# Key and value placement of two attention blocks redistributed among ScalarE, VectorE and GpSimd

## The edit

Five things, in both blocks. ScalarE makes all eight key copies, and makes them ahead of the square root of the norm; the hand-placed load of the Sqrt table goes, and that of Exp moves from behind the query copies to right behind the root. VectorE adds the value bias in two plain operations into a new tensor `Vb`. GpSimd multiplies `Vb` by the 0/1 tensor `vmask` into `V`, in four operations, in place of clearing it. The output bias is added to X by VectorE and no more by GpSimd. The queries are projected into two banks in turn (PV and PV + 1, where PV + 1 is also the bank of the key projection) in place of the four banks of the transposes, and the scores of a tile wait for the query block of that tile alone.

```diff
+    Vb = RB[:, 14848:15872].rearrange("p (b t e) -> p b t e", b=B, t=4)
...
         @block.vector
...
             norm_vector(dve, k, nm, own)
-            dve.wait_ge(k_placed, H // 4)
-            for h in range(H // 4, H // 2):
-                dve.tensor_scalar(Kh[:, :, h, :], PS[:, KB, :].rearrange("p (b c) -> p b c", b=B), k.head8[:, h:h + 1],
-                                  masked_bk[:, h:h + 1], ALU.mult, ALU.add).then_inc(k_placed, 1)
             dve.wait_ge(bv_loaded, 16)
             dve.wait_ge(v_ready, B)
-            dve.wait_ge(v_cleared, 1)
-            for u in range(2):
-                for a in range(2):
-                    rows, cols = slice(C * a, C * a + C), slice(8 * (2 * u + a), 8 * (2 * u + a) + 8)
-                    bias = bv[rows, :].rearrange("p (t e) -> p t e", t=4)[:, :, cols]
-                    dve.tensor_tensor(V[rows, :, :, u, cols], v_ps[rows, :, :, cols], over(bias, 1, B),
-                                      ALU.add).then_inc(v_placed, 1)
+            for h in range(2):
+                half = slice(h * B // 2, (h + 1) * B // 2)
+                dve.tensor_tensor(Vb[:, half].rearrange("p b t e -> p b (t e)"),
+                                  v_ps[:, half].rearrange("p b t e -> p b (t e)"), over(bv, 1, B // 2),
+                                  ALU.add).then_inc(v_biased, 1)
+            dve.wait_ge(nm.xn_ready, NT)
+            dve.tensor_tensor(k.X[:], k.X[:], over(k.row(f"bo{n}"), 1, NT), ALU.add).then_inc(biased, 1)
...
         @block.scalar
         def _(act):
-            act.preload_act_table(ACT.Sqrt)
+            act.wait_ge(bk_masked, 1)
+            act.wait_ge(k_ready, 1)
+            for h in range(H // 2):
+                act.activation(Kh[:, :, h, :], PS[:, KB, :].rearrange("p (b c) -> p b c", b=B), ACT.Identity,
+                               bias=masked_bk[:, h:h + 1], scale=k.head8[:, h:h + 1]).then_inc(k_placed, 1)
             act.wait_ge(nm.var_ready, 1)
             act.activation(k.mom[:, 6, :], k.mom[:, 4, :], ACT.Sqrt, bias=k.eps[:, 0:1],
                            scale=1.0 / D).then_inc(nm.std_ready, 1)
-            act.wait_ge(bk_masked, 1)
-            act.wait_ge(k_ready, 1)
-            for h in range(H // 4):
-                act.activation(Kh[:, :, h, :], PS[:, KB, :].rearrange("p (b c) -> p b c", b=B), ACT.Identity,
-                               bias=masked_bk[:, h:h + 1], scale=k.head8[:, h:h + 1]).then_inc(k_placed, 1)
+            act.preload_act_table(ACT.Exp)
...
             def store_q(q):
                 act.wait_ge(q_ready, q + 1)
-                act.activation(QT[:, bass.ts(q, BLK)], PS[:, q, :], ACT.Identity,
+                act.activation(QT[:, bass.ts(q, BLK)], PS[:, PV + q % 2, :], ACT.Identity,
                                bias=k.col(f"bq{n}")).then_inc(q_stored, 1)
...
             store_q(NB - 1)
-            act.preload_act_table(ACT.Exp)
...
         @block.gpsimd
         def _(pool):
             k.clear_last(pool)
-            pool.memset(V, 0.0).then_inc(v_cleared, 1)
             pool.wait_ge(nm.xn_ready, NT)
-            pool.tensor_tensor(k.X[:], k.X[:], over(k.row(f"bo{n}"), 1, NT), ALU.add).then_inc(biased, 1)
+            for h in range(2):
+                half = slice(h * B // 2, (h + 1) * B // 2)
+                pool.wait_ge(v_biased, h + 1)
+                for u in range(2):
+                    m = over(over(k.vmask[:, u, :], 1, 4), 1, B // 2)
+                    pool.tensor_tensor(V[:, half, :, u, :], Vb[:, half], m, ALU.mult).then_inc(v_placed, 1)
...
             def make_q(q):
                 pe.wait_ge(nm.xt_ready, q + 1)
-                pe.matmul(PS[:, q, :], wq, k.XT[:, bass.ts(q, BLK)], start=True,
+                if q == 1:
+                    pe.wait_ge(k_placed, H // 2)
+                if q >= 2:
+                    pe.wait_ge(q_stored, q - 1)
+                pe.matmul(PS[:, PV + q % 2, :], wq, k.XT[:, bass.ts(q, BLK)], start=True,
                           stop=True).then_inc(q_ready, 1)
...
             def scores(t):
                 b = t // 2
-                pe.wait_ge(q_stored, NB if t else NB // 2)
+                pe.wait_ge(q_stored, t // TPB + 1)
```

More of the change, by code:

```diff
@@ L1162, in narrow_attention @@
     vec, gps, bv_loaded = s("vector"), s("gpsimd"), s("bv_loaded")
-    v_ready, v_cleared, v_placed, k_ready, k_placed = s("v_ready"), s("v_cleared"), s("v_placed"), s("k_ready"), s("k_placed")
+    v_ready, v_biased, v_placed, k_ready, k_placed = s("v_ready"), s("v_biased"), s("v_placed"), s("k_ready"), s("k_placed")
     bk_masked, q_ready, q_stored, biased = s("bk_masked"), s("q_ready"), s("q_stored"), s("biased")
```

## The computation

```python
q = (query @ Wq.T + bq).reshape(N, S, H, D).transpose(0, 2, 1, 3)     # H = 16, D = 8
k = (key @ Wk.T + bk).reshape(N, T, H, D).transpose(0, 2, 1, 3)       # T = 64
v = (value @ Wv.T + bv).reshape(N, T, H, D).transpose(0, 2, 1, 3)
scores = jnp.einsum('nhsd,nhtd->nhst', q, k) / np.sqrt(D)
scores = jnp.where(attn_mask == 0, -jnp.inf, scores)
attn = jax.nn.softmax(scores, axis=-1)
out = jnp.einsum('nhst,nhtd->nhsd', attn, v)
out = out.transpose(0, 2, 1, 3).reshape(N, S, E)
return out @ Wo.T + bo
```

## Baseline

| | |
|---|---|
| median of 3 runs | 1466.45 us (1463.12 to 1466.59) |
| the profiled execution's own time | 1463.12 us |
| its span in the trace | 1461.4 us |
| mean granted clock of TensorE | 0.956 |
| busy, share of span: PE / DVE / ACT / POOL | 90% / 73% / 63% / 62% |
| block of layer 1 begins, its first softmax maximum | 270.5 us, 282.98 us |
| block of layer 2 begins, its first softmax maximum | 629.8 us, 645.07 us |

### Profiler output for the unedited kernel

One profiled execution on the slowest core, in us unless ns is written; L12 is line 12 of the kernel. 1 busy time (PEld: TensorE's weight loads), 2 busy tenths in 40 slices (PEclk: granted clock), 3 DMA queues, 4 the chain that ended last, 5 costly groups with the idle time before them and its releaser, 6 DMA issues. The chain is left out here.

```text
span 1461.4 us, 23141 instructions
## 1 busy us (share of the span) xinstructions
PE 1311.1 (90%) x7572; PEld 999.5 (68%) x7572; DVE 1072.7 (73%) x2234; ACT 926.6 (63%) x1415; POOL 908.1 (62%) x690
## 2 busy tenths in 40 slices
PE   8789999897788887889869999998989699999998
PEld 7767787565465666746657787886366576878786
DVE  6635455797699999979767866776477688877765
ACT  4568888653787886657546665555657476655554
POOL 3168898400899999822037775665167487665665
PEclk9789999998999999899779999999999899999999
DMA  7021111000000000040033445433200254444442
GB/s 263 1 60 47 48 45 34 2 2 1 1 1 1 1 0 0 0 176 2 1 109 125 124 127 179 127 126 93 104 1 1 91 118 117 121 122 121 121 133 85
DMA packets 51576, 103.48 MB, mean 71 GB/s; under 512 B 6248, under 2 KB 10928, under 8 KB 49936
## 3 DMA queue, kind: packets, MB, share of 16 engines
q1 hardware_dynamic: 51472, 102.17, 23.1%
HBM read 99.99 MB, written 2.16 MB: 70 GB/s over the span
## 5 line engine op out<-in xcount | busy, mean ns | idle before, releaser
L1572 POOL TENSOR_TENSOR RA<-RW 128x1024 f32<-128x1024 f32 x128 | 246.7, 1965 | 88.3 <-ACT RW L1533 88.3
L900 ACT ACTIVATE PS<-PS 128x512 f32<-128x512 f32 (+1 forms) x260 | 151.1, 582 | 192.2 <-PE PS L680 191.4
L1007 POOL TENSOR_TENSOR l2f_hid_rest<-RW,l2f_hid_high 128x512 fp32r<-128x512 f32 x128 | 165.6, 1293 | 130.0 <-ACT l2f_hid_high L892 128.7
L1007 POOL TENSOR_TENSOR l3f_hid_rest<-RW,l3f_hid_high 128x512 fp32r<-128x512 f32 x132 | 170.9, 1298 | 89.4 <-ACT l3f_hid_high L892 85.7
L1007 POOL TENSOR_TENSOR l0f_hid_rest<-RW,l0f_hid_high 128x512 fp32r<-128x512 f32 x128 | 165.0, 1291 | 55.1 <-ACT l0f_hid_high L892 46.5
L960 DVE TENSOR_TENSOR RW<-RW,PS 128x512 f32<-128x512 f32 (+1 forms) x260 | 178.6, 687 | 10.4 <-ACT PS L900 1.5
L1603 PE MATMUL PS<-identf,RA 128*128 128x128 f32 x1024 | 139.9, 288 | 37.0 <-DVE RA L1494 32.6
L1603 PEld LDWEIGHTS PS<-identf,RA 128*128 128x128 f32 x1024 | 118.1, 147 | 72.7 <-DVE RA L1494 69.5
L1494 DVE SCALAR_TENSOR_TENSOR RA<-RA,RW,PS 128x1024 f32<-128x1024 f32 x128 | 157.0, 1277 | 11.0 <-ACT PS L1539 10.8
L1539 ACT ACTIVATE PS<-RA 128x1024 f32<-128x1024 f32 x128 | 130.0, 1026 | 54.2 <-DVE RA L1494 51.6
L960 DVE TENSOR_TENSOR RW<-RD,PS 128x512 f32<-128x512 f32 x128 | 88.0, 688 | 98.5 <-ACT PS L900 89.9
(11 more groups left out here) (386 smaller groups left out, 3309.7 us busy)
## 6 DMA issues: line engine op xcount, KB each, us to landing
RD<-l2f_kept SPq DMA_DIRECT2D x128, 256.0 KB, 3.6
RB<-l3f_kept SPq DMA_DIRECT2D x128, 256.0 KB, 3.7
RD<-l0f_kept SPq DMA_DIRECT2D x32, 256.0 KB, 3.2
RA<-in_w SPq DMA_DIRECT2D x2, 2048.0 KB, 11.2
RA<-in_wg SPq DMA_DIRECT2D x2, 1024.0 KB, 9.8
RA<-in_wu SPq DMA_DIRECT2D x2, 1024.0 KB, 11.8
RA<-in_wd SPq DMA_DIRECT2D x2, 1024.0 KB, 13.5
RC<-in_wg SPq DMA_DIRECT2D x1, 2048.0 KB, 8.0
```

What stands on the lines that cost most here:

```text
L900: act.activation(gate, gate, e.func, bias=st.bias).then_inc(e.acted, 1)
L1007: pool.tensor_tensor(rest, hid, high, ALU.subtract).then_inc(e.hidden_ready, 1)
L1572: pool.tensor_tensor(*pair_scores(r, h), ALU.add).then_inc(added, 1)
```

## A guess before measuring

A serial chain through VectorE, ScalarE and TensorE was taken to bound the opening of each narrow attention. Losses of 5.9 and 3.8 us, 9.7 in sum, on 1466.45 us gave 1476 us, range 1471.5 to 1480.

## On the chip

Slower: a run takes 0.70% more time than it did.

| | before | after |
|---|---|---|
| median | 1466.45 us (1461.93 to 1470.57) | 1475.35 us (1474.11 to 1477.10) |
| ratio, 95% interval | | 1.0070 (1.0055 to 1.0087) |
| span of the profiled execution | 1461.4 us | 1472.6 us |
| mean granted clock of TensorE | 0.956 | 0.949 |

The kernel became 0.7% slower. The two traces can be set side by side by landmarks on VectorE: the first instruction of each changed block, its first softmax maximum, and the first instruction of the next block's norm.

The account below looks back on a forecast made before the run.

Parts of the forecast that it names:

- The root: Opening of both changed blocks, ScalarE: root starts 6.2 us later in the first block and 3.8 us later in the second.
- those statistics: Second block: key projection is ready at 631.1 us because the statistics of 16 tiles take time there.
- The table load: ScalarE, both blocks: the root's table load, 1.28 us, formerly in idle time, now follows the key copies.
- the delay passes the tile loop whole: VectorE's nearly gapless tile loop: a delay of the first maximum is carried to the end of the block.
- took off 0.7 us: First block, last normalised tile to first maximum: with VectorE freed of copies TensorE alone sets it, 0.7 us shorter.
- a lower clock of TensorE: First block: TensorE, idle longer, may start at a lower clock and return about as much as the 0.7 us.
- 5.9: First block: total loss of 5.9 us.
- where 3.8 was: Second block: total loss of 3.8 us, the lateness of its root.
- ScalarE's order: Opening of both blocks: all eight key copies, 5.5 us, stand ahead of the root and move onto the path.
- the additions on VectorE and the masking on GpSimd: Openings: VectorE's additions fit while TensorE prepares first scores; GpSimd's four products end about when the first tile is shifted.

## Afterwards

### Why the prediction was right, and where its reason was too narrow

The forecast was 1476 us, slower; measured were 1475.35 us against 1466.45.

**The main cause.** The change gives ScalarE eight key copies in place of four, 5.47 us, and puts them ahead of the norm's square root, with the table load of the root (1.28 us) behind them. VectorE had its variance at 273.85 us and waited 7.89 us for the root before it could normalise a tile. The first softmax maximum, from which a loop of 68 us runs almost without gaps, came 19.34 us after the start of the first block where it had been 12.49, and 18.61 where it had been 15.25. That is 10.2 us, and the kernel with this one part of the change alone (eight copies on ScalarE ahead of the root, none on VectorE) took 1477.23 us against 1465.43, with first maxima at 19.38 and 18.73 us. The other parts of the change are not needed for the loss.

**The sizes.** The large terms held. The root was forecast 6.2 and 3.8 us late; it was 6.1 (8.56 for 2.45 us from the block's start) and 3.86 (8.12 for 4.26). The blocks differ because in layer 2 VectorE first needs 3.2 us for the statistics of 16 tiles, which covers a part of the copies. The prediction named those statistics as the reason for the time of the key projection, which does not wait for them: it ended 1.2 us from the start of the second block, and 1.8 from that of the first. The table load was forecast to stand behind the copies, and it did, from 280.12 to 281.40 us. That the delay passes the tile loop whole was right to 0.02 us. The Trainium skill, "ScalarE: Activation LUTs", section "What ACT_TABLE_LOAD costs", gives about 1283 ns for a load and about 1380 ns of drain on top of it. The trace agrees with the first number (1.28 us); the second does not show here, as the load began 0.02 us behind the last copy and the root 0.01 us behind the load. With the load placed ahead of the copies the root came 1.42 and 1.47 us earlier.

**The small terms, and some luck.** For the first block the prediction took off 0.7 us, as VectorE was freed of its key copies, and let a lower clock of TensorE return about as much. With the 6.2 us of the root that makes 6.2, but 5.9 was written down. Both terms were off.

VectorE was not what the first maximum waited for. In the kernel before it stood idle for TensorE ahead of it, 0.65 us in the first block and 1.62 in the second. What was gained lay elsewhere: from the start of the normalisation to the first query projection 2.47 us passed in both blocks, for 2.96 and 2.89 before, a gain of 0.49 and 0.42. With four copies on ScalarE ahead of the root and VectorE keeping its own four, it was 2.47 and 2.46 us as well, so the gain does not hang on VectorE. In the kernel before, ScalarE's key copies stood between the root and its copy of the first transposed bank, which started right behind them (275.88 and 636.94 us). In the first block TensorE's value projections, which ended at 275.25 us, may have held the transposes too.

The clock cost more than was forecast. In the first block TensorE had no matmul for 4.8 us and was then granted 0.50 of its clock for 4.6 us, which is 1.2 GHz of 2.4. From the first projection to the first maximum 7.68 us passed, for 6.45 before. With fillers put into the wait the clock was 1.00 and that stretch 6.45 us again: the wait costs 1.2 us a second time. In the second block TensorE was granted 0.50 through the first projection before the change too (2.08 us, and 1.94 after it), and the stretch took 7.47 and 7.39 us. The Trainium skill, "TensorE: Matmul & The Clock Gate", section "What's actually happening", has the clock set by how busy the engine has recently been; these rows agree (0.50 behind the wait, 1.00 behind the fillers).

So the first block lost 6.11 - 0.49 + 1.23 = 6.85 us, where 5.9 was forecast, and the second 3.86 - 0.42 - 0.08 = 3.36, where 3.8 was. The two errors take each other off in part, and the code ahead of the blocks alone varies by more than either from one execution to another (up to 8.6 us). That the sum came within 1 us of the measured time is partly luck.

**Where the reason was too narrow.** The prediction named ScalarE's order as what moves onto the path. Order and amount both count, and their costs do not simply add. With the order alone changed on the kernel before (ScalarE's four copies put ahead of the root, the root's table load between them and the root, VectorE keeping its four), the first maximum came 3.81 and 0.32 us later than before. With eight copies there in place of four it came another 3.1 us later in each block, for 2.7 us more of ScalarE's work. But with the root put first again and everything else as changed, the kernel took 1477.51 us, no better than with the whole change: the first block gained 1.9 us and the second lost 1.95, and the openings were still 10.3 us longer than before. The eight copies and the Exp load then delayed ScalarE's copy of the first transposed bank to 8.89 and 11.25 us from the blocks' start (5.39 and 7.12 before), and TensorE waited for that. Ahead of the root or behind it, the eight copies stand between the norm and the first scores, as ScalarE is needed on both sides.

**What hid the rest.** It was forecast that the additions on VectorE and the masking on GpSimd would fit. In the whole change they did: VectorE still waited 1.79 us behind them, and GpSimd's four products ended at 293.98 us, 0.7 us before the first tile was shifted (294.67), behind which TensorE makes the third tile's scores. That was no property of those parts. Put alone on the kernel before, where the root is on time and VectorE keeps its copies, they made the two blocks 4.7 us longer, since VectorE's additions came last before the first maximum and the third tile's scores waited for GpSimd's 6.99 us of masking.

**What stays open.** How large each part would be in a kernel with four copies on ScalarE and the value path moved was not measured. The two query banks were not tried by themselves. The loss of 1.95 us in the second block with the root first was read from its trace and not isolated, and so was the gain of 0.4 to 0.5 us ahead of the first projection.

### What to carry to other kernels

An engine that serves a serial chain at two places (here the root, and the copies out of PSUM) has no idle time to give in that stretch: count all its work up to its last service on the chain. With eight copies a change of order only moved the wait from one service to the other; with four, the order by itself still cost 4.1 us in the two blocks. Work that "fits" beside a late chain is measured against the lateness; test it again with the chain on time. When a wait of TensorE grows by several microseconds, look at the granted clock of the stretch behind it, and add what the same matmuls cost at the lower level.

### What the runs showed that I had not expected

- A pause of VectorE: in the kernel before, two tiny operations of the norm in the first changed block lasted 1.64 and 1.55 us, where they take 0.17 in the second block and in the whole change. They began while GpSimd cleared `V`, and ended within 0.05 us of its end. The same holds in the two other kernels that clear `V` (copies ahead of the root, with eight and with four), and in the five kernels that do not clear it there is no pause. In the second block the clearing ran beside VectorE's statistics, which took 3.18 us with it and without it. In the two kernels without the clearing whose root waits for no copies, the root came at 1.26 us for 2.45. So the change, by leaving out the clearing, also takes away a delay of 1.2 us, which the late root hides. Why these operations wait and the statistics do not, no run shows.

```profile
270.83 1.81 POOL L1301 MEMSET RB<- 128x2048 f32 x1 [4.66 <-POOLq L1123]
...
271.04 1.64 DVE L225 TENSOR_SCALAR mom<-mom 128x16 f32<-128x16 f32 x1
271.12 1.55 DVE L226 SCALAR_TENSOR_TENSOR mom<-mom 128x16 f32<-128x16 f32 x1
```

- GpSimd's product of 2048 elements in four pieces took 7.00 us, but not in equal parts: three pieces took 1.27 us each and the second 3.32, in both blocks of all five kernels that have it. The second piece began while VectorE added the output bias (2048 elements, 3.05 us, 287.35 to 290.40) and ended 1.1 us behind that addition. It looks as if the two operations held each other up; neither was measured without the other. If so, about 2 us of the 7.00 come from their coinciding (an estimate, 3.32 less 1.27).

```profile
286.98 1.28 POOL L1303 TENSOR_TENSOR RB<-RB,vmask 128x512 f32<-128x512 f32 x1 [18.43 <-DVE RB L1205]
288.21 3.32 POOL L1303 TENSOR_TENSOR RB<-RB,vmask 128x512 f32<-128x512 f32 x1
```

- Unchanged code ahead of the first changed block ended up to 8.6 us apart from one profiled execution to another (270.5 to 279.1 us), about as much as the change itself is worth.
